# The first row-maximum scores of four heads from an fp32 projection of their own, with the second lane's parts on another engine

## The diff under test

For x below 12 (heads 0 to 3 of lane 0) the chunk order is all four heads of chunk 0, then of chunk 1, then of chunk 2. The row-maximum scores of these steps are taken in fp32 from QB and KB, in which each head has 32 rows (8 elements times four combinations of plain and exchanged, multiplied by cosine and sine tables, so that the sum over the 32 rows is the score of the rotated vectors). QB and KB come from a projection of their own whose weights ScalarE gathers from w1st. The second scoring, for the exponential, still reads the bf16 layout. The transfers of the layout go in the order of units 1, 0, 2; lane 1's store moves behind the first laying of maxima. Lane 1's sums, rests and low parts move from VectorE to GpSimd. The values of lane 1 are projected after step 2. In STEPS, five steps move from slot 0 to slot 1; VectorE's product by the cosines, its second group of steps and ScalarE's first group change their places within a slot.

```diff
-MERGE_TURN, MERGE_ADD, ROOT, NORMALISE, FIRST_TURN = (83, 130), (84, 131), (86, 133), (86, 135), (91, 138)
+MERGE_TURN, MERGE_ADD, ROOT, NORMALISE, FIRST_TURN = (83, 130), (84, 132), (86, 133), (86, 135), (91, 138)
...
-STEPS = {..., 0: (0, 2, 2, 2, 3, 6), 1: (2, 2, 0, 0, 0, 0)}
+STEPS = {..., 0: (0, 2, 2, 2, 3, 1), 1: (2, 1, 0, 2, 4, 0)}
...
+def chunk_at(x):
+    if x < UNIT_STEPS:
+        return x % UNIT, x // UNIT
+    return divmod(x, PARTS1)
...
+        QB, KB = RS[0][:, 0:S], RS[0][:, S:2 * S]
+        head_tables = RS[1].rearrange("p (w s) -> p w s", w=2)
+        head_w = QN[:, 0:2 * P].rearrange("p (w i g e) -> p w i g e", w=2, i=UNIT, g=4)
...
 # SyncE
+            sp.dma_start(head_tables, t["head_rope"]).then_inc(masks_in, 16)
...
-            for w in range(2):
-                store(0, w)
             sp.wait_ge(cleared, 2 * RING)
-            for u in range(2):
-                lay_out(u)
             for e in range(RING):
                 sp.dma_start(KA[e][MAX_ROWS:MAX_ROWS + SPLIT, :, :], t["ones"]).then_inc(ones_in[e], 16)
             for w in range(2):
-                store(1, w)
-            lay_out(2)
+                store(0, w)
+            for u in (1, 0, 2):
+                lay_out(u)
...
                     if u == 0:
+                        for w in range(2):
+                            store(1, w)
                         lay_out(RING - 1)
...
 # TensorE
+            def head_project():
+                pe.wait_ge(head_weights, 8)
+                for w in range(2):
+                    pe.matmul(ps[:, 5 + w, :], head_w[:, w, :, :, :].rearrange("p i g e -> p (i g e)"), XT_in[0],
+                              start=True, stop=True).then_inc(proj[0], 1)
+
+            def head_rows(h):
+                return slice(h * 4 * E1, (h + 1) * 4 * E1)
...
+                    if x < UNIT_STEPS:
+                        last = pe.matmul(dst[:, c0:c0 + w], QB[head_rows(h), qt * P:(qt + 1) * P],
+                                         KB[head_rows(h), 0:w], start=True, stop=True)
+                        continue
...
+            for w in range(2):
+                open_project(0, w)
+            head_project()
+            open_values(0)
+            open_turn(1)
+            for w in range(2):
+                open_project(1, w)
             for x in range(ALONE):
                 attention_step(x)
+                if x == 2:
+                    open_values(1)
...
 # VectorE
+            def head_rotate():
+                v.wait_ge(masks_in, 16 * N_MASKS)
+                for w, heads in enumerate((QB, KB)):
+                    v.wait_ge(proj[0], 4 + w + 1)
+                    v.tensor_tensor(heads, ps[:, 5 + w, :], head_tables[:, w, :], ALU.mult).then_inc(heads_ready, 1)
...
+            head_rotate()
+            for w in range(2):
+                open_rotate(1, w)      # its two products alone; the sum is GpSimd's
...
-                if second_next is not None and second_next < EARLY:
-                    rotate_by_cos(second_next)
                 attention(0)
                 if before is not None:
                     over_sums(before)
-                attention(1)
                 if second is not None:
                     gate_up(second, 2)
                 if now is not None:
                     maxima(now)
+                attention(1)
                 if second_next is not None:
                     norms(second_next)
+                if second_next is not None and second_next < EARLY:
+                    rotate_by_cos(second_next)
...
 # ScalarE: gather_heads (eight copies into head_w) after open_xt(0); in a slot
+                attention(0)
                 if before is not None:
                     o_over(before)
                 if now is not None:
                     exps(now)
-                attention(0)
...
 # GpSimd
+            def second_parts():
+                z = LANES - 1
+                for w in range(2):
+                    g.wait_ge(roped[z][w], 2)
+                    g.tensor_tensor(rope_t[w], rope_t[w], rope_s[w], ALU.add).then_inc(rope_sum[z], 1)
+                for w in range(2):
+                    g.wait_ge(part_hi[z], w + 1)
+                    g.tensor_tensor(rope_s[w], rope_t[w], qkp[z][:, w, 0, :], ALU.subtract).then_inc(part_res[z], 1)
+                for w in range(2):
+                    g.wait_ge(part_mid[z], w + 1)
+                    g.tensor_tensor(qkp[z][:, w, 2, :], rope_s[w], qkp[z][:, w, 1, :],
+                                    ALU.subtract).then_inc(parts[z], 1)
```

More of the change, by code:

```diff
@@ L76 @@
 VALUES_EVERY = 1
-MERGE_TURN, MERGE_ADD, ROOT, NORMALISE, FIRST_TURN = (83, 130), (84, 131), (86, 133), (86, 135), (91, 138)
+MERGE_TURN, MERGE_ADD, ROOT, NORMALISE, FIRST_TURN = (83, 130), (84, 132), (86, 133), (86, 135), (91, 138)
 EARLY = 4
 ALONE = 83
-STEPS = {-3: (1, 3, 5, 4, 0, 0), -2: (2, 2, 2, 0, 6, 2), -1: (2, 2, 0, 2, 2, 2), 0: (0, 2, 2, 2, 3, 6), 1: (2, 2, 0, 0, 0, 0)}
+STEPS = {-3: (1, 3, 5, 4, 0, 0), -2: (2, 2, 2, 0, 6, 2), -1: (2, 2, 0, 2, 2, 2), 0: (0, 2, 2, 2, 3, 1), 1: (2, 1, 0, 2, 4, 0)}
 WARM_UPS, WARM_BETWEEN = 28, 3
@@ L265, in build @@
         first_made, made, tables = sem("first_made"), sem("made"), sem("tables")
-        cleared = sem("cleared")
+        cleared, heads_ready, head_weights = sem("cleared"), sem("heads_ready"), sem("head_weights")
         rest_in = sem("rest_in")
@@ L302, in build @@
         fin, y_out = sem("fin"), sem("y_out")
-        N_MASKS = 3
+        N_MASKS = 4
         N_REST = 2 + 4 + 4 + 1
@@ L340, in lay_out @@
                 for w in range(2):
-                    if h0 == 0:
+                    if u in (1, UNITS):
                         sp.wait_ge(stored[w][z], 16 * (1, SPLIT)[w])
@@ L491, in open_values @@
                 mm.then_inc(v1_done[z], 1)
+            def head_project():
[5 more added lines that the diff above has]
+                return slice(h * 4 * E1, (h + 1) * 4 * E1)
             def scores_max(x):
-                h, c = divmod(x, PARTS1)
+                h, c = chunk_at(x)
                 e = h // UNIT % RING
-                if c == 0 and h % UNIT == 0:
+                if x == 0:
+                    pe.wait_ge(heads_ready, 2)
+                elif c == 0 and h % UNIT == 0 and x >= UNIT_STEPS:
                     pe.wait_ge(laid[e], 16 * 2 * SPLIT * (h // UNIT // RING + 1))
@@ L514, in scores_exp @@
                 if y == 0:
-                    pe.wait_ge(masks_in, 16 * N_MASKS)
+                    pe.wait_ge(laid[e], 16 * 2 * SPLIT)
                     for n in range(RING):
@@ L857, in open_rotate @@
                 v.tensor_tensor(rope_s[w], ps[:, 2 * w + 1, :], sin1, ALU.mult).then_inc(roped[z][w], 1)
+                if z:
+                    return
                 v.wait_ge(roped[z][w], 2)
@@ L1048, in _ @@
             v.wait_ge(rope_in, 16 * 2)
[L1049 to L1056, removed]
+            for w in range(2):
+                open_rotate(0, w)
+            for w in range(2):
+                open_rest(0, w)
+            for w in range(2):
+                open_low(0, w)
+            head_rotate()
+            for w in range(2):
+                open_rotate(1, w)
             for x in range(ALONE):
@@ L1126, in open_xt, with gather_heads @@
                 a.copy(XT_in[z], lane_ps[z]).then_inc(in_xt[z], 1)
+            def gather_heads():
+                a.wait_ge(w1st_in, 16)
+                for w in range(2):
+                    for n in range(4):
+                        turned = n // 2 if w else n % 2
+                        src = w1st[:, 2 * w + turned, :].rearrange("p (e h) -> p h e", h=H1)[:, 0:UNIT, :]
+                        a.copy(head_w[:, w, :, n, :], src).then_inc(head_weights, 1)
             def open_high(z, w):
@@ L1273, in _ @@
             open_xt(0)
+            gather_heads()
             for z in range(LANES):
@@ L1440, in _ @@
             second_normalise()
+            second_parts()
             for x in range(ALONE):
@@ L1491, in constants @@
     const["sin1"] = (np.sin(angle).astype(f)[:, e // 2] * np.where(e % 2, f(1), f(-1))).T
+    n, e = np.divmod(np.arange(4 * E1), E1)
+    cos, sin = np.cos(angle).astype(f)[:, e // 2].T, (np.sin(angle).astype(f)[:, e // 2] * np.where(e % 2, f(1), f(-1))).T
+    heads = np.stack([np.where((turned == 1)[:, None], sin, cos) for turned in (n % 2, n // 2)], 1)
+    const["head_rope"] = np.tile(heads, (UNIT, 1, 1))
     half = np.arange(0, E2, 2, dtype=f)
```

## The program it belongs to

```python
# x: 16 x 512 x 128
def attn(x, wq, wk, wv, wo):                     # 16 heads of width 8, causal
    q, k, v = (split_heads(x @ w.T) for w in (wq, wk, wv))
    q = q * cos + rotate_half(q) * sin
    k = k * cos + rotate_half(k) * sin
    scores = einsum('bhqd,bhkd->bhqk', q, k) / sqrt(8)
    pattern = softmax(where(causal_mask, lowest, scores))
    return merge(einsum('bhqk,bhkd->bhqd', pattern, v)) @ wo.T

x = x + attn(layernorm(x), ...)
x = x + block(layernorm(x), ...)   # two layers: local attention (8 heads of 64, window 64), gated MLP
```

## Baseline

| | |
|---|---|
| time, median of 3 runs | 338.58 us (338.26 to 340.6) |
| profiled execution, its own time | 337.65 us |
| its span, slowest core (others from 333.4) | 335.9 us |
| granted clock of TensorE, by core | 0.948 to 0.959 |
| PE busy | 279.7 us (83%) |
| DVE busy | 238.5 us (71%) |
| ACT busy | 222.8 us (66%) |
| POOL busy | 182.4 us (54%) |

### One profiled run, no edit

The page is one execution under the profiler, slowest core; times in us unless marked ns, Lnnn a source line. Parts: engine busy times, 40 slices in busy tenths (PEclk is TensorE's granted clock), DMA queues, the critical chain, the costliest instruction groups (busy, mean ns, idle before and its releaser), DMA issues.

```text
span 335.9 us, 7118 instructions; the slowest of 8 cores (333.4 to 335.9 us)
## 1 busy us (share of the span) xinstructions
PE 279.7 (83%) x2475; PEld 173.2 (52%) x2475; DVE 238.5 (71%) x859; ACT 222.8 (66%) x439; POOL 182.4 (54%) x203
## 2 busy tenths in 40 slices
PE   8682798999869789828889989989989999899774
PEld 3250243443424334517656666666767666666563
DVE  6866998898876658296775786777676857965343
ACT  6232046767637877507879789789699697795721
POOL 6500114584324999363886796687669668820000
PEclk9976559999999999977999999999999999999989
DMA  6136523654303001010110111011011101111100
GB/s 154 49 98 159 149 74 127 172 128 140 98 3 95 1 2 33 2 32 6 33 37 6 36 36 38 4 38 34 5 38 37 33 6 39 47 38 29 29 20 19
DMA packets 15313, 17.79 MB, mean 53 GB/s; under 512 B 5268, under 2 KB 11041, under 8 KB 15277
## 3 DMA queue, kind: packets, MB, share of 16 engines
q1 hardware_dynamic: 15277, 17.33, 20.2%
HBM read 10.35 MB, written 2.10 MB: 37 GB/s over the span
## 4 chain that ended last, share of the span: by engine, by line
PE 35%; ACT 25%; DVE 20%; issue 9%; POOL 5%; DMA 4%; SPq 2%; ACTq 0%; DVEq 0%; POOLq 0%
DVE ps L877 8%; ACT PX L1209 6%; PE ps L460 5%; PE ps L612 5%; PE ps L553 4%; PE ps L663 3%; DVE PX L943 3%; PE ps L729 3%; PE ps L627 3%; PE ps L507 3%; PE ps L647 3%; ACT L1113 2%; PE ps L524 2%; ACT L1249 2%; ACT G L1249 2%
## 5 line engine op out<-in xcount | busy, mean ns | idle before, releaser
L877 DVE CUSTOM_DVE_ANT_0 ps<-ps,causal 128x512 f32<-128x512 f32 (+3 forms) x128 | 59.2, 521 | 11.5 <-PE ps L507 10.8
L1409 POOL TENSOR_TENSOR inv<-ss,nhalf 128x16 f32<-128x16 f32 x16 | 46.9, 2931 | 1.3
L507 PE MATMUL ps<-KA,QA 96*128 96x512 bf16 (+3 forms) x128 | 36.6, 348 | 12.7 <-DVE nmax L877 6.3
L1425 POOL TENSOR_TENSOR RS<-RAW,rot 128x512 f32<-128x512 f32 x32 | 44.1, 1383 | 1.0 <-ACT RAW L1199 0.9
L1209 ACT ACTIVATE PX<-PX,nm 128x128 f32<-128x128 f32 x128 | 39.1, 390 | 0.3 <-DVE nm L943 0.3
L524 PE MATMUL ps<-QA,KA 128*128 128x512 bf16 (+3 forms) x128 | 33.4, 311 | 3.3 <-ACT PT L1162 2.1
L943 DVE CUSTOM_DVE_ANT_0 PX<-ps,band 128x128 f32<-128x128 f32 x128 | 28.2, 285 | 5.9 <-PE ps L647 5.8
L612 PE MATMUL ps<-wqkv,ZT 128*128 128x512 f32 x64 | 30.9, 605 | 0.9 <-ACT ZT L1173 0.9
L1162 ACT ACTIVATE PT<-ps 128x512 f32<-128x512 f32 (+1 forms) x48 | 23.1, 533 | 12.0 <-PE ps L524 11.6
L1162 ACT ACTIVATE opened<-ps 128x512 f32<-128x512 f32 (+1 forms) x48 | 23.4, 533 | 11.6 <-PE ps L524 11.3
L507 PEld LDWEIGHTS ps<-KA,QA 96*128 96x128 bf16 x128 | 11.6, 104 | 37.8 <-DVE nmax L877 23.9
(11 more groups left out here) (143 smaller groups left out, 691.3 us busy)
## 6 DMA issues: line engine op xcount, KB each, us to landing
V_even<-V_odd SPq DMA_DIRECT2D x32, 130.0 KB, 2.3
QA<-parts SPq DMA_DIRECT2D x24, 96.0 KB
KA<-parts SPq DMA_DIRECT2D x24, 96.0 KB
wqkv<-in_wqkv SPq DMA_DIRECT2D x2, 768.0 KB, 5.8
parts<-opened SPq DMA_DIRECT2D x2, 384.0 KB, 4.4
parts<-opened SPq DMA_DIRECT2D x6, 128.0 KB
w<-in_w SPq DMA_DIRECT2D x1, 682.0 KB
X<-in_x SPq DMA_DIRECT2D x2, 256.0 KB, 5.1
```

What stands on the lines that cost most here:

```text
L507: last = pe.matmul(dst[:, c0:c0 + w], QA[e][0:MAX_ROWS, h % UNIT, qt * P:(qt + 1) * P], KA[e][0:MAX_ROWS, h % UNIT, 0:w], start=True, stop ...
L877: ins = v.tensor_tensor_reduce(for_max(x)[:, c0:c0 + w], for_max(x)[:, c0:c0 + w], causal[:, S - w:S], -1.0, -NEG, ALU.add, ALU.min, nmax[ ...
L1409: g.tensor_tensor(inv[m % 2][:, :], ss[:, :], nhalf[:, :], ALU.pow).then_inc(inv_ready, 1)
L1425: ins = g.tensor_tensor(turned[:, w, :, :, :], by_half[:, w, :, :, :], table[:, w, :, :].unsqueeze(1).to_broadcast([P, H2, 2, E2 // 2]), A ...
```

## A guess before measuring

It took the opening to be bound by TensorE's wait for the keys' layout, then VectorE, later alternating with TensorE. 338.6 - 6.1 (earlier start) + 1.5 (fp32 scores) - 2.0 (slots) gives 332 us, range 327.5 to 336.5.

## Measured

Change in run time: -1.2%.

| | before | changed |
|---|---|---|
| time, median of 4 runs each | 339.12 us | 335.14 us (334.76 to 335.82) |
| ratio, 95% interval | | 0.9881 (0.9852 to 0.9909) |
| profiled execution, its own time | 337.65 us | 334.76 us |
| its span, slowest core | 335.9 us (core 0) | 333.0 us (core 6) |
| mean span of the eight cores | 334.6 us | 331.3 us |

The account below looks back on a forecast made before the run.

Parts of the forecast that it names:

- The wait for the layout goes: Opening: TensorE's 5.98 us wait for the last copy of the keys, a round trip through memory, leaves the start.
- Scoring may begin near 24.6 instead of 30.68, 6.1 us less: Opening: after VectorE's lane 0 parts (20.46 us), two products and four rotations, scoring starts 6.1 us earlier.
- The fp32 scores cost 1.5 us, if the four row groups overlap: First twelve steps: about 0.5 us of latency and 1 us of slower steps, 1.5 us added.
- The way to the other side, scores one after another and 342 us: First twelve steps: serial fp32 scores at half clock, 1.84 us against 0.6, cost some 12 us; slower by over 1%: 0.06.
- The stage as a whole should move with its start: Attention after the opening: VectorE bounds, later alternating with TensorE, so the whole stage shifts with its start (6.1 us less).
- 2 us from the slots: Lane 1's chain: 2.29 us cosine product goes behind the normalisation, nine steps over slot 1 instead of four; 2 us less.

## Review

### Why the direction was right and the gain too large

The prediction had 332 us, within 327.5 to 336.5. Measured were 335.14 us, 4.0 us less than before where 6.6 were forecast. Starts and step times below are means over the eight cores of one profiled execution of each kernel.

**The main cause of the outcome.** Scoring no longer waits for the bf16 layout to come back through DRAM, and lane 1's chain no longer holds the cosine product; the gain has these two parts, of about the same size. The new opening alone brought 0.48% (ratio 0.9952, interval 0.9912 to 0.9992, 1.6 us). The re-spread of five attention steps over two slots, with the cosine product moved, alone brought 0.53% (ratio 0.9947, interval 0.9922 to 0.9972, 1.8 us). Together they took 0.9881 of the time before. The opening's part is small because TensorE's first score starts 4.3 us earlier, 1.5 us are given back to fp32 in the first twelve steps, and 1.0 of the 2.8 that are left is lost before the first item of the local layers.

**"The wait for the layout goes" held.** TensorE's wait of 5.98 us ahead of its first score is gone, and ahead of the scores of the next four heads it waits for no transfer.

**"Scoring may begin near 24.6 instead of 30.68, 6.1 us less" failed in size.** This is the term of the sum that was mis-sized most. The first score on TensorE started at 30.1 us before and 25.8 after, 4.3 us less. Half a microsecond of the difference is that 30.68 was the figure of one core, and a late one. The rest is a transfer that the prediction left out: 512 KB of new tables share the queue with lane 1's input, which VectorE began to use at 10.3 us before and 11.2 after; GpSimd's normalisation of it gates ScalarE, which casts lane 0's parts behind it, and these gate VectorE. With the tables held back until that input had landed, VectorE began on it at 10.2 us and TensorE's first score started at 24.60 us.

**"The fp32 scores cost 1.5 us, if the four row groups overlap" held.** From the first score to the first row maximum it took 0.76 us before and 1.24 after, and the twelve steps took 7.15 and 8.17 us: 0.5 us of latency and 1.0 us of slower steps, as the prediction had put them. It had named no row for either figure, and with the same opening code the steps took 9.23 us in another execution, so the exact hit is in part luck. The groups do overlap: three fp32 scores of 512 columns took 1.13 us on three row groups. The Trainium skill, page "TensorE: Matmul & The Clock Gate", section "Part 3: Packing small matmuls — row/col tiling", reports a measured speedup of 3.07 for four row tiles. By this trace three scores in 1.13 us stand against three projections of the same width at 0.92 each, a factor of 2.4 for three groups, which agrees in kind.

**What fp32 costs against bf16.** With the operands of the first twelve steps in bf16 and nothing else different, the kernel took 332.05 us, 3.1 us less by the medians and 2.5 by the ratios (0.9808 against 0.9881). Some 1.8 us of it stand in the opening: 0.8 us less from first score to first maximum (0.41 against 1.24) and 0.9 less for the twelve steps (7.23 against 8.17). The maxima are then those of rounded operands.

**The way to the other side, scores one after another and 342 us, was rightly named and its sum too high.** With the three chunks of a head behind each other, so that consecutive steps use one row group, the twelve steps took 13.9 us and the kernel 341.2 us. That is 6.8 us more for the steps than before, where the prediction had 12; the time comes near 342 all the same because the head start was smaller too. The changed kernel is kept from it by its order, in which consecutive steps take different heads and so different row groups.

**"The stage as a whole should move with its start" failed.** The changed kernel leads by 2.8 us after its twelfth step and still when ScalarE copies the turned maxima of the seventh group of twelve steps, but by 1.8 when it copies the projection of the first item. On six of its eight cores the stretch between these two copies took 10.3 to 11.3 us, on the other two and on seven of the eight before 9.0. The six are just those on which the granted clock fell to 0.50 within the stretch. In all eight kernels traced here, 64 cores, it is the same: 10.1 to 11.4 us on the 23 cores with such a fall, 9.0 on the 41 without.

**Why starting earlier still did not help.** With the tables held back the first maximum came 1.2 us earlier and the time stayed within the spread of the runs (334.71 us), as the twelve steps took 9.22 us instead of 8.17. On five of eight cores TensorE's granted clock was down to 0.50 (1.2 of 2.4 GHz) by 26 us or just after, against one in the changed kernel, and there the fp32 passes could not feed VectorE: on one of them it was busy for 2.29 of 4 us where it had been for 3.88. Over the four kernels with fp32 scores in this order, the ten cores whose clock fell between 24 and 27 us took 9.1 to 10.7 us for the twelve steps, the other 22 took 7.5 to 8.4. Whether the earlier start brought the early fall is not shown, since the kernel with the new opening alone and the tables in their place, whose first maximum came 0.9 us later than with them held back, had it on four cores. Filling TensorE's idle gaps left no core with it, but a later fall around 31 to 34 us stayed, and the time changed by 0.9 us at best. In bf16 the clock fell as well and cost nothing: it is passes times clock that matters.

**"2 us from the slots" held, through a different sum.** Taking the 2.29 us cosine product out of lane 1's chain and spreading the steps brought lane 1's turned input 3.95 us earlier (156.56 to 152.61 us, slots changed alone). The projection that had waited for it then ran at half clock and took 3.78 us instead of 1.98, on all eight cores, and 1.47 us were left two items on; the kernel took 0.53%, 1.8 us, less.

**What stays open.** What makes the clock fall ahead of the first item (96 us), and on which cores it falls early at the opening (26 us), was not tried beyond the filled gaps. The means are of single profiled executions, and the 0.7 to 1.3 us by which bf16 gains more in time than in the opening are not accounted for.

### What to carry to other kernels

A detour around a round trip through memory is worth the wait less what the detour costs at the clock that TensorE has just there: count its passes at half clock too if TensorE was idle ahead of it (the projection that came to lie behind an idle gap took 3.78 us and not 1.98), and count the transfers that it adds to a queue that others wait on. Matmuls on 32 rows cost little here when consecutive ones used different row groups (twelve steps in 8.2 us), and much when they used the same one (13.9 us). Take the start of a wait as a mean over the cores: the first score started between 29.1 and 31.0 us on the eight cores of the kernel before.

### What the runs showed of the hardware

- Row groups: three 32-row fp32 matmuls of 512 columns on three row groups (six instructions in the trace) took 1.13 us; four on one row group (512, 384, 128 and 256 columns, eight instructions) 2.39 us, at a granted clock of 1.00 both times.
- The granted clock fell from 1.00 to 0.50 while TensorE was recorded busy without a gap: with the gaps filled, core 4 was busy for 4.00 of 4.00 us from 28 to 32 us at a mean of 0.90 and for 4.00 of 4.00 from 32 to 36 at 0.50. The matmuls from 28.0 to 34.9 us were fp32 ones on 32 rows.
- The eight cores of one execution differed by over 2 us in the twelve steps (8.03 to 10.69 us with the tables held back), with the moment at which each one's clock fell.
- The same opening code met the low clock at 26 us on one core of eight in one execution and on four of eight in another.
- One stretch of attention steps ahead of the first item took 9.0 us on each of 41 cores and 10.1 to 11.4 us on the 23 cores whose granted clock fell to 0.50 within it.
